# TensorE transposes y of the last four tiles in place of a trip through memory, with four changes of order

## The chip, the cores and the metric

The kernel runs on the eight cores of one Trainium2 chip. Each core works on its own two sequences of 1024 tokens and never speaks to another. The time is device microseconds of one execution, that of the slowest core, and lower is better. A core has a matmul engine (TensorE, PE in the rows), a vector engine (VectorE, DVE), an activation engine (ScalarE, ACT), GpSimd (POOL) and SyncE (SP), which here only starts DMA transfers. Each engine works through its own instructions in order, and semaphores tie the engines together.

## The reference, cut to what matters

One layer of linear attention and one gated feed-forward layer that mixes each token with the one before it, each with a residual and a layer norm behind it. x is 16 x 1024 x 512 in float32.

```python
q, k, v = split(x @ Wqkv.T + bqkv, 3)
q, k = rope(rmsnorm(q, gq)), rope(rmsnorm(k, gk))        # 16 heads of 32
qf, kf = relu(q), relu(k)
vk = einsum('bhlp,bhld->bhpd', [v, 1], kf)
res = einsum('bhpd,bhld->bhlp', vk, qf)
attn = res[..., :-1] / (res[..., -1:] + 1e-6)
y = layernorm(x + rmsnorm(attn @ Wout.T + bout, gout))

y_prev = [0, y[:, :-1]]                                  # the token before
xr = mu_r * y + (1 - mu_r) * y_prev
xk = mu_k * y + (1 - mu_k) * y_prev
out = sigmoid(xr @ W_r.T) * (square(relu(xk @ W_k.T)) @ W_v.T)
return layernorm(y + out)
```

## The kernel before

**Tiles and slots.** A core has 2048 tokens: 16 tiles of 128 tokens, 8 tiles to a sequence, and 8 mixing blocks of two tiles (BT = 2). The program is a list of slots s = 0 to 32, and every engine walks it in its own loop. In slots 0 to 15 tile s gets its k, q and v products. The attention output of tile n = s - 9 (ATTN_LAG) is made in slots 9 to 24: q is divided by its denominator on VectorE, transposed by TensorE into the bank psum_t (q_transposes), split by ScalarE (q_high) and VectorE (q_low), and multiplied (o_product, into psum_o, where ScalarE's o_bias has put the bias first). One slot later y of that tile is finished (o_norm, h_stats, y_write). From slot 16 (MIX_START) on, block b takes slots 16 + 2b and 17 + 2b: key_product, receptance_product for its two tiles, then value_product for its two tiles. In the second half of a slot pair the other engines prepare the mixing inputs of block b + 1.

**Every product is three.** Operands are split into a high part (ScalarE) and a remainder (VectorE or GpSimd), and TensorE does hi x hi, hi x lo, lo x hi (lines 414, 416, 417). mixed_high and mixed_low make such parts of the mixing inputs, key_act and key_low those of the squared keys, mix_w_low those of the weights.

**How y turns round.** The mixing products need y with channels on the partitions. VectorE transposes a tile in 32 x 32 squares (y_transpose, line 1079, into y_blocks), SP stores it to memory in four DMAs (y_leave, line 315, into y_mid), and fetches it back in four DMAs with the squares at their places (y_return, line 333, into yT). ScalarE's before_part (line 770) multiplies yT of the token before by 1 - mu, and VectorE's mixed (line 1099) adds mu times yT of the token itself; mixed_high, mixed_low and the key product follow. token_before on GpSimd copies the last column of the block before.

**The order on SP.** SP's transfers stand in one queue in the order of its loop, and each is held back by its own waits. In slot 16 that order is: the weights of W_v, the residual rows of tile 7, then

```python
                if within(s - Y_LAG, TILES) is not None:
                    y_leave(s - Y_LAG)
                if s == MIX_START:
                    for t in range(BT):
                        y_return(BT + t)
```

so tile 4 leaves (Y_LAG is 12) before tiles 2 and 3, which are block 1, come back. y_leave(t) waits until VectorE has transposed tile t.

**The order on ScalarE in slot 17.** q_high(8), then before_part(1, 0 to 3), which waits for the eight fetches of tiles 2 and 3, then o_bias(8).

Of the kernel before, what the change touches and what calls it, by code (L numbers as in the profile page):

```python
# [31 lines left out]
P = 128  # L32
# [19 lines left out]
def postnorm_layer(nc, x, x_T, w_kqv, b_kqv, g_kq, w_out, b_out, g_out, w_ffn, mu_rk,  # L52
# [12 lines left out]
    BT = 2  # L65
# [11 lines left out]
    LAST = TILES - 1  # L77
    HALVES = [slice(0, D // 2), slice(D // 2, D)]
# [31 lines left out]
    with ctx:  # L110
# [139 lines left out]

        d_yb, y_out, y_back = sem("d_yb"), sem("y_out"), [sem("y_back0"), sem("y_back1")]
# [39 lines left out]
        def _(sp):  # L291
# [64 lines left out]
            for s in range(SLOTS):  # L356
# [25 lines left out]
                if within(s - Y_LAG, TILES) is not None:  # L382
                    y_leave(s - Y_LAG)
# [17 lines left out]
        def _(pe):  # L401
# [197 lines left out]
            for s in range(MIX_START, SLOTS - 1):  # L599
# [11 lines left out]
                elif not second:  # L611
# [20 lines left out]
        def _(act):  # L632
# [124 lines left out]

            def before_part(b, i):

                c = i % KC  # L760
                if i == 0:
                    act.wait_ge(y_back[b % 2], Y_BACK * (b // 2 + 1))
# [72 lines left out]
            for s in range(1, MIX_START):  # L835
# [26 lines left out]
                if s == TB + 1:  # L862
# [3 lines left out]
                    for c in range(KC):  # L866
                        fold_high(0, c)
                if s > 1:
# [5 lines left out]
                if n is not None:  # L874
# [9 lines left out]
            for s in range(MIX_START, SLOTS - 1):  # L884
# [23 lines left out]
                elif not second:  # L908
# [14 lines left out]
                    if attn_tile(s + 1) is None:  # L923
                        if m is not None:
                            y_write(m)
                        z_write(BT * b - 1)
                    gate_of(BT * b)
                else:
                    if n is not None:
# [11 lines left out]
                    if b + 1 < BLOCKS:  # L941
                        mixed_high(b + 1, 0)
                        for i in range(KC, KC + 2):
                            before_part(b + 1, i)
                        mixed_high(b + 1, 1)
                        for i in range(KC + 2, 2 * KC):
                            before_part(b + 1, i)
                    gate_of(BT * b + 1)
                    if key_mix_ahead(b + 1):
# [17 lines left out]
        def _(dve):  # L967
# [204 lines left out]
            for s in range(1, MIX_START):  # L1172
# [29 lines left out]
                if n is not None:  # L1202
# [7 lines left out]
            for s in range(MIX_START, SLOTS):  # L1210
                n, m = attn_tile(s), tail_tile(s)
                b, second = mix_slot(s)
                if s == MIX_START:
# [11 lines left out]
                    y_transpose(s - Y_LAG)  # L1225
# [3 lines left out]
                    for i in range(PAIRS):  # L1229
                        key_low(0, i)  # L1230
                        for c in (2 * i, 2 * i + 1):
                            mix_w_low(val_hi, val_lo, val_stage, a_val, d_val, c)
                elif b == BLOCKS:
                    last_stats()
                    last_write()
                elif not second:
# [11 lines left out]
                    if n is None and s - Y_LAG < TILES:  # L1248
# [7 lines left out]
                    if n is not None:  # L1256
# [261 lines left out]
```

## Time and profile before

| | us |
|---|---|
| median of 3 runs (356.61 to 356.78) | 356.71 |
| the profiled execution | 356.95 |
| span of its slowest core (core 5) | 355.2 |
| spans of the eight cores | 352.4 to 355.2 |
| TensorE busy in that span | 341.9 |
| VectorE busy | 271.8 |
| ScalarE busy | 227.0 |
| GpSimd busy | 174.2 |

The mean granted clock of TensorE lies between 0.994 and 0.998 of full speed on all cores. How to read the rows further down: a timeline row is the start in us from the span's start, the length in us, the engine, the line in the kernel, the operation with output <- input, and how many were merged; in brackets the time that the engine stood idle before it, with the instruction that ended the idle time. The ends of matmuls are modelled, so a record of TensorE is longer than its place in the queue; the distance from start to start is what one costs. "area" is one large buffer that many tiles share: yT, the mixing inputs, z and the gates lie in it.

### The profile page before, as it was taken

The page shows a single profiled execution, that of the slowest core. Times are in us where ns is not written, and L with a number is a line of the kernel's source. Part 1 is how long each engine was busy: PE and PEld are TensorE (multiplying, and loading weights), DVE is VectorE, ACT ScalarE, POOL GpSimd, SP SyncE. Part 2 cuts the span into 40 slices and gives each one's busy share as a digit, 9 for nine tenths or more (in the row PEclk, how much of TensorE's full clock was granted, in tenths as well). Part 3 has the DMA queues.
Part 4 walks back from the last instruction along what each step waited for, and adds up shares of the span by engine and source line. Part 5 has one row for each costly group of instructions (what it writes and reads, how often), then busy time and mean ns, then how long its engine had stood idle before and what let it go on. Part 6 is the DMA issues. An engine that isn't in the chain of part 4 may idle for free.

```text
span 355.2 us, 6463 instructions; the slowest of 8 cores (352.4 to 355.2 us)
## 1 busy us (share of the span) xinstructions
PE 341.9 (96%) x2167; PEld 283.1 (80%) x2167; DVE 271.8 (77%) x472; ACT 227.0 (64%) x463; POOL 174.2 (49%) x279
## 2 busy tenths in 40 slices
PE   8999999999999999999999999999999999989992
PEld 6787888888678888888777798898988989878872
DVE  3668765555889788886889999999999576584735
ACT  4766656567665566655779667577677775565641
POOL 2026754544316676557655358284583675132411
PEclk9999999999999999999999999999999999999998
DMA  7996000111102222136514143441434323332011
GB/s 167 326 309 206 31 32 30 31 30 61 59 1 61 59 62 57 33 80 116 173 53 77 43 76 89 115 109 37 111 93 108 87 72 88 90 85 68 31 47 72
DMA packets 54947, 30.84 MB, mean 87 GB/s; under 512 B 35585, under 2 KB 44417, under 8 KB 54914
## 3 DMA queue, kind: packets, MB, share of 16 engines
q1 hardware_dynamic: 54770, 30.29, 31.8%
q8 instruction: 17, 0.28, 0.3%
q14 instruction: 16, 0.13, 0.1%
q10 hardware_dynamic: 144, 0.13, 0.1%
HBM read 22.03 MB, written 8.39 MB: 86 GB/s over the span
## 4 chain that ended last, share of the span: by engine, by line
PE 40%; DVE 26%; issue 14%; POOL 5%; SPq 5%; DMA 5%; ACT 3%; DVEq 0%; POOLq 0%; ACTq 0%
DVE area L1099 4%; DMA y_mid<-y_blocks 4%; PE psum_v L414 4%; DVE stats L1067 4%; PE psum_v L416 3%; PE psum_v L417 3%; PE psum_q L414 3%; PE psum_q L416 3%; PE psum_k L414 3%; PE psum_k L416 3%; PE psum_q L417 3%; PE psum_k L417 3%; SPq L333 3%; DVE q_prod L1031 2%; DVE area_r L1111 2%
## 5 line engine op out<-in xcount | busy, mean ns | idle before, releaser
L1290 POOL TENSOR_TENSOR area<-area 128x256 f32<-128x256 f32 x32 | 24.1, 774 | 48.4 <-DVE area L1001 48.4
L1347 POOL TENSOR_SCALAR var_eps<-mean_var 128x1 f32<-128x1 f32 x31 | 10.9, 351 | 65.5 <-DVE mean_var L1069 64.8
L414 PE MATMUL psum_q<-wa_hi,key_hi 128*128 128x256 f32 x128 | 36.9, 288 | 2.1 <-DVE wa_lo L1106 2.1
L414 PE MATMUL psum_v<-wa_hi,area_r 128*128 128x512 f32 (+1 forms) x92 | 36.7, 398 | 0.0
L417 PE MATMUL psum_q<-wa_hi,key_lo 128*128 128x256 f32 x128 | 36.2, 283 | 0.0
L416 PE MATMUL psum_q<-wa_lo,key_hi 128*128 128x256 f32 x128 | 36.2, 283 | 0.0
L416 PE MATMUL psum_v<-wa_lo,area_r 128*128 128x512 f32 (+1 forms) x92 | 35.5, 386 | 0.0
L417 PE MATMUL psum_v<-wa_hi,area_r 128*128 128x512 f32 (+1 forms) x92 | 35.5, 386 | 0.0
L1384 POOL TENSOR_TENSOR wa_lo<-area,wa_hi 128x512 fp32r<-128x512 f32 x16 | 23.1, 1465 | 20.1 <-ACT wa_hi L782 20.1
L770 ACT ACTIVATE area<-area,mu_rest 128x256 f32<-128x256 f32 x56 | 24.5, 500 | 10.6 <-DMA area<-y_mid 10.6
L1290 POOL TENSOR_TENSOR q_ring<-area 128x256 f32<-128x256 f32 x32 | 24.1, 774 | 14.5 <-DVE area L1001 14.5
L1099 DVE SCALAR_TENSOR_TENSOR area<-area,mu 128x256 f32<-128x256 f32 x64 | 26.2, 472 | 3.1 <-ACT area L770 3.1
L1342 POOL TENSOR_TENSOR h_sum<-h_sum,x_res 128x512 f32<-128x512 f32 x16 | 23.0, 1437 | 10.9 <-DVE h_sum L1062 10.9
L782 ACT ACTIVATE wa_hi<-area 128x512 fp32r<-128x512 f32 x32 | 19.6, 624 | 12.4 <-DVE area L1099 12.4
L414 PEld LDWEIGHTS psum_q<-wa_hi,key_hi 128*128 128x128 f32 x128 | 24.5, 191 | 3.4 <-issue 2.3
L414 PE MATMUL psum_o<-fold_hi,qT_hi 128*128 128x512 f32 x64 | 25.7, 401 | 0.7 <-DVE qT_lo L1056 0.7
L414 PE MATMUL psum_k<-wa_hi,area_r 128*128 128x512 f32 x64 | 25.2, 394 | 0.6 <-DVE wa_lo L971 0.6
L414 PE MATMUL psum_q<-wa_hi,area_r 128*128 128x512 f32 x64 | 25.3, 395 | 0.0
L416 PE MATMUL psum_o<-fold_lo,qT_hi 128*128 128x512 f32 x64 | 25.0, 390 | 0.0
L416 PE MATMUL psum_k<-wa_lo,wa_hi 128*128 128x512 f32 x64 | 25.0, 390 | 0.0
L417 PE MATMUL psum_o<-fold_hi,qT_lo 128*128 128x512 f32 x64 | 24.9, 390 | 0.0
L414 PE MATMUL psum_k<-wa_hi 128*128 128x512 f32 x64 | 24.9, 390 | 0.0
(188 smaller groups left out, 1038.1 us busy)
## 6 DMA issues: line engine op xcount, KB each, us to landing
area<-x_T SPq DMA_DIRECT2D x16, 256.0 KB, 2.7
x_res<-x SPq DMA_DIRECT2D x16, 256.0 KB, 3.5
y_mid<-y_blocks SPq DMA_DIRECT2D x64, 64.0 KB
area<-y_mid SPq DMA_DIRECT2D x64, 64.0 KB, 2.8
out<-area SPq DMA_DIRECT2D x15, 256.0 KB, 2.8
y<-w_kqv SPq DMA_DIRECT2D x8, 256.0 KB, 6.9
y<-w_ffn SPq DMA_DIRECT2D x6, 256.0 KB, 8.1
q_ring<-w_kqv SPq DMA_DIRECT2D x4, 256.0 KB, 8.2
```

The source lines that it names most:

```text
L333: sp.dma_start(yT[:, b % 2, :, first:first + SQ_SIDE], y_mid[t, g].rearrange("j f (c t) -> (j f) c t", t=SQ_SIDE)).then_inc(y_back[b % 2], 16)
L414: nc.tensor.matmul(psum, lhs_hi(c), rhs_hi(c), start=(c == 0 and not onto), stop=False, skip_group_check=onto)
L416: nc.tensor.matmul(psum, lhs_hi(c), rhs_lo(c), start=False, stop=False, skip_group_check=onto)
L417: last = nc.tensor.matmul(psum, lhs_lo(c), rhs_hi(c), start=False, stop=(c == KC - 1), skip_group_check=onto)
L770: nc.scalar.activation((mix_k, mix_r)[i // KC][:, c], yT[:, b % 2, c, 0:BLK], ACT.Copy, scale=mu_rest[:, 1 - i // KC, c:c + 1]).then_inc(a ...
L782: nc.scalar.activation(hi[:, c:c + 2], mix[:, c:c + 2], ACT.Copy).then_inc(a_m, 1)
L1067: nc.vector.bn_stats(stats[:, place, 0, :], src).then_inc(stats_done, 1)
L1099: nc.vector.scalar_tensor_tensor(out=mix, in0=y_part, scalar=mu[:, 1 - i // KC, c:c + 1], in1=rest, op0=ALU.mult, op1=ALU.add).then_inc(d_ ...
L1290: last = nc.gpsimd.tensor_tensor(parts[0][:, :, side], parts[1][:, :, side], parts[2][:, :, 1 - side], ALU.add)
L1342: nc.gpsimd.tensor_tensor(h_sum[:, n % 2, :], h_sum[:, n % 2, :], x_res[:, n % 2, :], ALU.add) \
L1347: nc.gpsimd.tensor_scalar(var_eps[:, place, n:n + 1], mean_var[:, place, n, 1:2], LN_EPS, None, ALU.add).then_inc(eps_added, 1)
L1384: nc.gpsimd.tensor_tensor(xr_lo[:, c], mix_r[:, c], f32(xr_hi[:, c]), ALU.subtract).then_inc(p_ml, 1)
```

## The change

For tiles 12 to 15 (PE_FROM on; blocks 6 and 7) y is no longer transposed on VectorE and sent through memory. TensorE transposes it in four instructions per tile into psum_t, which is free once the last q is through it, and ScalarE copies the bank into yT (y_take). Sets for tiles 12 and 13 stand in slot 25, for 14 in slot 26, for 15 in slot 27. Four changes of order go with it: in slot 9 q_high and q_low stand ahead of the biases and of q_gain; in slot 16 y_transpose(4) stands at the end of VectorE's list; from slot 24 on ScalarE's mixed_high(b + 1, 0) and (b + 1, 1) stand around z_write in the first slot of a block; in the last block z_write stands behind the second key_act.

```diff
+    PE_FROM = TILES - 2 * BT
...
-                if within(s - Y_LAG, TILES) is not None:
+                if within(s - Y_LAG, PE_FROM) is not None:
                     y_leave(s - Y_LAG)
...
-                if s > MIX_START and within(s - Y_LAG, TILES) is not None:
+                if s > MIX_START and within(s - Y_LAG, PE_FROM) is not None:
...
+            def y_transposes(t):
+
+                pe.wait_ge(a_yw, t + 1)
+                if t == PE_FROM:
+                    pe.wait_ge(d_qT, TILES)
+                need(pe, a_yT, t - PE_FROM)
+                for c in range(KC):
+                    last = nc.tensor.transpose(chunks(psum_t)[:, c], y[:, t % Y_RING, c * P:(c + 1) * P], ident[:, :])
+                last.then_inc(t_yT, 1)
...
                     receptance_product(BT * b)
+                    if b == 5:
+                        y_transposes(14)
...
+                    if b == 4:
+                        y_transposes(12)
                     value_product(BT * b)
+                    if b == 4:
+                        y_transposes(13)
+                    elif b == 5:
+                        y_transposes(15)
...
+            def y_take(t):
+                b, i = divmod(t, BT)
+                act.wait_ge(t_yT, t - PE_FROM + 1)
+                act.wait_ge(d_m, 2 * KC * (b - 1))
+                if i == 0:
+
+                    act.wait_ge(p_c, b)
+                nc.scalar.activation(yT[:, b % 2, :, 1 + i * P:1 + (i + 1) * P], chunks(psum_t), ACT.Copy) \
+                    .then_inc(a_yT, 1)
...
                     for c in range(KC):
                         fold_high(0, c)
+                    q_high(n)
...
-                if n is not None:
+                if n is not None and s != TB + 1:
                     q_high(n)
...
-                    z_write(BT * b - 2)
+                    if b < BLOCKS - 1:
+                        z_write(BT * b - 2)
                     key_act(b, 1)
+                    if b == BLOCKS - 1:
+                        z_write(BT * b - 2)
...
+                        if b + 1 < BLOCKS:
+                            mixed_high(b + 1, 0)
                         z_write(BT * b - 1)
+                        if b + 1 < BLOCKS:
+                            mixed_high(b + 1, 1)
                     gate_of(BT * b)
+                    if b == 5:
+                        y_take(14)
...
+                if s == TB + 1:
+                    q_low(n)
                 q_gain(s)
...
-                    y_transpose(s - Y_LAG)
                     fold_low(1)
...
                         for c in (2 * i, 2 * i + 1):
                             mix_w_low(val_hi, val_lo, val_stage, a_val, d_val, c)
+                    y_transpose(s - Y_LAG)
```

**VectorE in slot 16.** Before, the transpose of y tile 4 stands behind the remainders of W_r (L976) and ahead of the four parts of fold_lo (L1020):

```order
L976 TENSOR_TENSOR wa_lo<-q_ring,wa_hi 128x512 x2
L1079 STREAM_TRANSPOSE y_blocks<-y 128x4x4x32
L1020 TENSOR_TENSOR fold_lo<-psum_k0,fold_hi 128x512
L1020 TENSOR_TENSOR fold_lo<-psum_kv,fold_hi 128x512
L1020 TENSOR_TENSOR fold_lo<-psum_v,fold_hi 128x512
```

In the changed kernel it stands behind the two key_low (L1163) and the remainders of W_v (L1028), at the end of the slot; the next row, o_norm, belongs to slot 17:

```order
L1163 TENSOR_TENSOR area_r<-area,area_r 128x512
L1028 TENSOR_TENSOR wa_lo<-area,wa_hi 128x512 x2
L1163 TENSOR_TENSOR area_r<-area,area_r 128x512
L1028 TENSOR_TENSOR wa_lo<-area,wa_hi 128x512 x2
L1131 STREAM_TRANSPOSE y_blocks<-y 128x4x4x32
L1114 SCALAR_TENSOR_TENSOR h_sum<-psum_o,rms,gain_o 128x512
```

It moved back by 13 rows.

**SP in slots 16 and 17.** In the changed kernel the order there is as before: the weights of W_v, the residual rows of tile 7, the four stores of tile 4 (y_mid<-y_blocks), the eight fetches of tiles 2 and 3 (area<-y_mid), the residual rows of tile 8, the four stores of tile 5:

```order
L373 DMA area<-w_ffn 128x512 x4
L377 DMA x_res<-x 128x512
L318 DMA y_mid<-y_blocks 4x32x128 x4
L336 DMA area<-y_mid 128x4x32 x8
L377 DMA x_res<-x 128x512
L318 DMA y_mid<-y_blocks 4x32x128 x4
```

Nothing moved here; the rows are shown for what the stores and the fetches stand behind.

**ScalarE in slots 24 and 25 (block 4).** Before, y_write(14) and z_write(7) (both L802) stand together, then the gate (L798), then mixed_high (L782) between the last four before_part (L770):

```order
L770 ACTIVATE area<-area,mu_rest 128x256 x4
L802 ACTIVATE y<-h_sum,shift,inv_std 128x512
L802 ACTIVATE area<-area,shift,inv_std 128x512
L798 ACTIVATE area<-psum_k0 128x512
L782 ACTIVATE wa_hi<-area 128x2x256
L770 ACTIVATE area<-area,mu_rest 128x256 x2
L782 ACTIVATE wa_hi<-area 128x2x256
L770 ACTIVATE area<-area,mu_rest 128x256 x2
L798 ACTIVATE area<-psum_k1 128x512
```

In the changed kernel mixed_high is L816, before_part L804, the gate L832, and the two y_take are L786:

```order
L804 ACTIVATE area<-area,mu_rest 128x256 x4
L836 ACTIVATE y<-h_sum,shift,inv_std 128x512
L816 ACTIVATE wa_hi<-area 128x2x256
L836 ACTIVATE area<-area,shift,inv_std 128x512
L816 ACTIVATE wa_hi<-area 128x2x256
L832 ACTIVATE area<-psum_k0 128x512
L786 ACTIVATE area<-psum_t 128x4x128
L804 ACTIVATE area<-area,mu_rest 128x256 x4
L832 ACTIVATE area<-psum_k1 128x512
L786 ACTIVATE area<-psum_t 128x4x128
```

The two mixed_high went ahead of the gate, one on each side of z_write, and a copy of psum_t came in behind each gate.

## Rows read from the trace of the kernel before

**Rows 1.** The page, part 1: busy us, share of the span, instructions.
```profile
PE 341.9 (96%) x2167; PEld 283.1 (80%) x2167; DVE 271.8 (77%) x472; ACT 227.0 (64%) x463; POOL 174.2 (49%) x279
```

**Rows 2.** Timeline of SP's queue in slots 16 and 17.
```profile
187.25 2.25 SPq L315 DMA_DIRECT2D y_mid<-y_blocks  x4
189.63 5.16 SPq L333 DMA_DIRECT2D area<-y_mid  x8
```

**Rows 3.** Timeline of VectorE in slot 16.
```profile
186.52 0.70 DVE L1079 STREAM_TRANSPOSE y_blocks<-y 128x512 f32<-128x512 f32 x1
...
192.36 0.69 DVE L1111 TENSOR_TENSOR area_r<-area,area_r 128x512 fp32r<-128x512 f32 x1
...
195.98 0.74 DVE L1062 SCALAR_TENSOR_TENSOR h_sum<-psum_o,rms,gain_o 128x512 f32<-128x512 f32 x1
```

**Rows 4.** Timeline of ScalarE in slots 16 and 17.
```profile
191.64 0.62 ACT L793 ACTIVATE area<-area 128x512 f32<-128x512 f32 x1
...
197.46 1.71 ACT L770 ACTIVATE area<-area,mu_rest 128x256 f32<-128x256 f32 x4 [2.56 <-DMA area<-y_mid]
199.07 0.58 ACT L653 ACTIVATE psum_o<-bias_o 128x512 f32<-128x512 f32 x1
```

**Rows 5.** Timeline of TensorE in slot 17, receptance of tile 1 and output of tile 8.
```profile
199.54 0.39 PE L417 MATMUL psum_k<-wa_hi,wa_lo 128*128 128x512 f32 x1
199.80 0.47 PE L414 MATMUL psum_o<-fold_hi,qT_hi 128*128 128x512 f32 x1
```

**Rows 6.** Timeline of TensorE in slot 24, transposes of q tile 15 between two products.
```profile
274.13 0.39 PE L417 MATMUL psum_v<-wa_hi,area_r 128*128 128x512 f32 x1
274.36 0.60 PE L501 MATMUL psum_t<-ident,q_scaled 128*128 128x128 f32 x4
274.71 0.36 PE L414 MATMUL psum_q<-wa_hi,key_hi 128*128 128x256 f32 x1
```

**Rows 7.** Timeline of all engines at the last tile.
```profile
348.33 0.28 PE L417 MATMUL psum_v<-wa_hi,area_r 128*128 128x256 f32 x1
...
349.43 0.41 DVE L1136 TENSOR_TENSOR area<-psum_v,area 128x256 f32<-128x256 f32 x1
```

**Rows 8.** Windows at the end: length, busy us of five engines, granted clock, DMA, GB/s.
```profile
352.50:353.00 0.50, 0.00 (x0) 0.00 (x0) 0.00 (x0) 0.00 (x0) 0.00 (x0) 0.50 0.00 0
```

**Rows 9.** Timeline of TensorE at the start, core 5.
```profile
3.23 2.33 PE L555 MATMUL psum_t<-ones_r 128*128 128x512 f32 x5
...
7.07 0.73 PE L561 MATMUL psum_t<-ones_r 128*128 128x512 f32 x2
```

**Rows 10.** The same on core 3.
```profile
4.89 0.39 PE L405 MATMUL psum_k<-fold_hi,ones_r 128*128 128x512 f32 x1
```

**Rows 11.** Timeline of all engines in slot 9.
```profile
99.35 0.58 ACT L653 ACTIVATE psum_o<-bias_o 128x512 f32<-128x512 f32 x1
...
100.16 0.39 PE L417 MATMUL psum_v<-wa_hi,area_r 128*128 128x512 f32 x1
...
100.48 0.69 DVE L1056 TENSOR_TENSOR qT_lo<-psum_t,qT_hi 128x512 fp32r<-128x512 f32 x1 [1.16 <-ACT qT_hi L756]
...
101.22 0.50 PE L414 MATMUL psum_o<-fold_hi,qT_hi 128*128 128x512 f32 x1 [0.68 <-DVE qT_lo L1056]
```

**Rows 12.** Timeline of TensorE in blocks 6 and 7.
```profile
312.29 0.36 PE L414 MATMUL psum_q<-wa_hi,key_hi 128*128 128x256 f32 x1 [1.30 <-DVE wa_lo L1106]
...
313.51 0.39 PE L414 MATMUL psum_q<-wa_hi,key_hi 128*128 128x256 f32 x1 [0.28 <-DVE wa_lo L1106]
...
329.97 0.35 PE L414 MATMUL psum_q<-wa_hi,key_hi 128*128 128x256 f32 x1 [0.24 <-DVE wa_lo L1106]
...
341.37 0.50 PE L414 MATMUL psum_kv<-wa_hi,area_r 128*128 128x512 f32 x1 [0.76 <-DVE area_r L1111]
```

**Rows 13.** Timeline of ScalarE in blocks 5 and 7.
```profile
308.00 1.71 ACT L770 ACTIVATE area<-area,mu_rest 128x256 f32<-128x256 f32 x4 [4.39 <-DMA area<-y_mid]
...
338.03 0.82 ACT L802 ACTIVATE area<-area,shift,inv_std 128x512 f32<-128x512 f32 x1 [2.37 <-POOL shift L1355]
```

More of the change, by code:

```diff
@@ L249, in postnorm_layer @@
         p_ve, p_is, p_sh, a_yw = sem("p_ve"), sem("p_is"), sem("p_sh"), sem("a_yw")
+        t_yT, a_yT = sem("t_yT"), sem("a_yT")
         d_yb, y_out, y_back = sem("d_yb"), sem("y_out"), [sem("y_back0"), sem("y_back1")]
@@ L761, in before_part @@
                 if i == 0:
-                    act.wait_ge(y_back[b % 2], Y_BACK * (b // 2 + 1))
+                    if BT * b < PE_FROM:
+                        act.wait_ge(y_back[b % 2], Y_BACK * (b // 2 + 1))
+                    else:
+                        act.wait_ge(a_yT, BT * (b + 1) - PE_FROM)
                     act.wait_ge(p_c, b + 1)
@@ L925, in _ @@
                             y_write(m)
+                        if b + 1 < BLOCKS:
+                            mixed_high(b + 1, 0)
                         z_write(BT * b - 1)
+                        if b + 1 < BLOCKS:
+                            mixed_high(b + 1, 1)
                     gate_of(BT * b)
-                else:
+                    if b == 5:
+                        y_take(14)
+                else:
+                    if b == 4:
+                        y_take(12)
                     if n is not None:
@@ L941, in _ @@
                     if b + 1 < BLOCKS:
-                        mixed_high(b + 1, 0)
+                        if n is not None:
+                            mixed_high(b + 1, 0)
                         for i in range(KC, KC + 2):
                             before_part(b + 1, i)
-                        mixed_high(b + 1, 1)
+                        if n is not None:
+                            mixed_high(b + 1, 1)
                         for i in range(KC + 2, 2 * KC):
@@ L948, in _ @@
                     gate_of(BT * b + 1)
+                    if b == 4:
+                        y_take(13)
+                    elif b == 5:
+                        y_take(15)
                     if key_mix_ahead(b + 1):
@@ L1200, in _ @@
                     h_stats(m)
+                if s == TB + 1:
+                    q_low(n)
                 q_gain(s)
-                if n is not None:
+                if n is not None and s != TB + 1:
                     q_low(n)
@@ L1247, in _ @@
                         h_stats(m)
-                    if n is None and s - Y_LAG < TILES:
+                    if n is None and s - Y_LAG < PE_FROM:
                         y_transpose(s - Y_LAG)
@@ L1255, in _ @@
                             mixed(b + 1, i)
-                    if n is not None:
+                    if n is not None and s - Y_LAG < PE_FROM:
                         y_transpose(s - Y_LAG)
@@ L1274, in _ @@
                         mixed_low(b + 1, 1)
-                    if s - Y_LAG < TILES:
+                    if s - Y_LAG < PE_FROM:
                         y_transpose(s - Y_LAG)
@@ L1362, in token_before @@
                 need(pool, d_m, 2 * KC * (b - 1))
-                if b > 0:
+                if b > 0 and BT * (b - 1) < PE_FROM:
                     pool.wait_ge(y_back[(b - 1) % 2], Y_BACK * ((b + 1) // 2))
+                elif b > 0:
+                    pool.wait_ge(a_yT, BT * b - PE_FROM)
                 if b % SEQ_BLOCKS == 0:
```

## Prediction

> **What bounds the kernel now.** I read the page first, then the waits and the timelines of the three stretches that the change touches. On the page TensorE is busy for 96% of the span [rows 1]: nearly the whole program is one queue of matmuls, a microsecond taken from another engine is worth nothing unless a matmul was waiting for it, and every wait put in front of a matmul is paid in full. So I look for three things: the waits in front of matmuls that the change takes away, what it adds to TensorE's queue, and the waits that it makes.
>
> The stretch that matters most is the one in which the first mixing block (slots 16 and 17) hands over to the second. SP works through its queue in the order of the code. There it sends y tile 4 out to memory, and only behind that does it fetch tiles 2 and 3 back: the four stores start at 187.25, right after VectorE's transpose of tile 4 (186.52, 0.70 long), and the eight fetches start at 189.63 and take 5.16 to issue [rows 2, 3]. ScalarE waits 2.56 us for these fetches at 197.46, in front of the first four products for block 1, and the bias into psum_o stands right behind them in its queue, at 199.07 [rows 4]. TensorE's output product of tile 8 needs that bias. It starts at 199.80, while the matmul before it starts at 199.54 [rows 5]; at the spacing of 0.23 us that such matmuls keep (274.13 to 274.36 [rows 6]) it could have started at 199.77. The slack of this whole chain is 0.03 us.
>
> **The moved transpose (slot 16): a stall.** The change puts y_transpose(4) behind fold_low, the query scaling, both key_low and the four weight remainders of W_v. SP's order isn't touched, so y_return(2) and y_return(3) still stand behind y_leave(4), which waits for that transpose. In the trace VectorE finishes the last of those instructions at 195.98 [rows 3]. With the transpose gone from ahead of them they could all move up by at most its 0.63, to 195.35. But key_low at 192.36 [rows 3] needs the square whose record ends at 192.26 (191.64 plus 0.62 [rows 4]), so almost nothing moves: I take 195.91 as the start of the transpose against 186.52, which is 9.39 later. From there all that follows is a chain of fixed steps (stores, fetches, landing, four products, bias), and since the slack was 0.03, the output product starts 9.39 later. Queued behind it on TensorE is everything that is left; nothing there can go ahead, as its queue is in order. Queued behind ScalarE's wait are the mixing inputs of block 1, but those have the output product and a value product (24 matmuls of 0.23, 5.5 us) as cover. On SP the residual load of tile 8 is queued behind the fetches; it is used after the output product, so it is covered too. Whatever the move gives to the products ahead of the stall only makes the stall longer: nothing. Bounds: 8.8 to 9.4.
>
> **The clock.** TensorE then stands still for more than 9 us. What a pause of that size costs, this trace doesn't show in the middle. It shows the end, where the last matmul is over at 348.61 [rows 7] and the granted clock reads 0.50 from 352.5 on [rows 8], which is 1.2 of 2.4 GHz; and it shows the start, where nine matmuls of 512 columns take from 3.23 to 7.07, so 0.43 each, 0.20 more than the 0.23 of later ones [rows 9]. With the four before 3.23 and the first of the pair at 7.07, core 5 has issued 14 at the slow pace, core 3 nine at most (its pace is the fast one by 4.89 [rows 10]). So the price lies between nothing and 14 x 0.20 = 2.8 us. I take 2.2, between the two cores, as nearest to the start's rows. The Trainium skill's page "TensorE: Matmul & The Clock Gate" (Part 1, the HAM clock gate) says that the slow clock is the default and that activity lifts it, so that a pause brings it back; the trace's end agrees with that, and by it the whole sum would keep this term.
>
> **The order in slot 9: a gain.** The matmul of v tile 9 at 100.16 is the last before the output product of tile 0, which could follow at 100.39 and starts at 101.22, with a recorded wait for qT_lo [rows 11]. VectorE had waited 1.16 for qT_hi, which ScalarE made only after two biases. VectorE was free at 99.32 (100.48 less 1.16), after a q_gain that now stands behind; with q_high ahead of the biases and q_low ahead of q_gain, qT_lo is done around 99.4. The other input is the bias at 99.35, done at 99.93 [rows 11], also before 100.39. So 0.83 goes. q_gain comes 0.6 later, but VectorE loses its wait of 1.16 there, so all behind it comes sooner. TensorE has no other wait up to slot 16, so the 0.83 arrives there, and the stall starts and ends 0.83 earlier: net 9.39 - 0.83 = 8.56. Bounds for this term: 0 to 0.83.
>
> **The transposes on TensorE and the end: a gain.** From block 6 on TensorE waits in the old kernel. The key product of block 6 starts at 312.29 after 1.30 idle and waits again at 313.51 (0.28); block 7 does the same at 329.97 (0.24, and 0.28 in the middle), and the value product of tile 14 waits 0.76 at 341.37 [rows 12]. Together 2.86. A record ends 0.16 after the next could have started (0.39 long at a spacing of 0.23), which makes 3.66 for five waits, and each restart costs about 0.1: 4.1 us. The first four have one cause: ScalarE waits for y from memory, 4.39 at 308.00 [rows 13]. The fifth is z_write, which waits 2.37 for GpSimd at 338.03 [rows 13] in front of the second key_act; the change puts it behind. I expect all five to go.
>
> For it TensorE gets 16 transposes of 128x128. The nearest row is that of q, with the same operation, type and bank: four start at 274.36 and the next product at 274.71 [rows 6]. That is 0.35, or 0.60 by the length of the record; I take 0.44, since the first matmul behind them is also a little slow, so 4 x 0.44 = 1.76 (1.4 to 2.4). The Trainium skill's "VectorE: DVE Perf Modes" (The three transpose paths) speaks against this edit: it gives 390 ns for one 128x128 bf16 transpose on TensorE. By that figure 16 would be 6.2 us, and the forecast 4.5 later; the row of this kernel decides, with 0.11 for one.
>
> The four copies on ScalarE (about 0.6 each, as the bias in [rows 11]) lie in its wait of 4.39. The four transposes that VectorE loses, with SP's 32 transfers, ended on no matmul except through that memory trip. The stats of tile 14 also come sooner: VectorE's second half of the last tile starts 0.82 after TensorE's end (348.61 to 349.43 [rows 7]); with the stats out of the way it starts at once, which gives about 0.8 more. So the end gains 4.1 - 1.76 + 0.8 = 3.1 us (bounds 1.7 to 3.5: transposes at 0.60 and no gain in the tail, or transposes at 0.35).
>
> **The sum.** The profiled execution took 356.95 us, a span of 355.2 and 1.75 around it; it is 0.24 above the median of 356.71. 356.95 + 8.56 + 2.2 - 3.1 = 364.6; on the median's scale 364.3 us, 2.1% slower.
>
> **The rivals.**
> *The stall doesn't come* (faster). It would take SP to fetch tiles 2 and 3 without waiting for tile 4's transpose, or ScalarE's wait to be covered. The kernel is slower by the sum only if the transpose is late by more than about 3.9 us (3.1 + 0.83); below that the gains win. Against it: SP's rows follow the code's order and start 0.03 after the transpose, and the slack is 0.03. Then 356.7 - 0.83 - 3.1 = 352.8. Chance 0.06.
> *The stall comes, the clock costs nothing.* TensorE resumes at 2.4 GHz: 362.1. For it: no row shows a slow matmul after a pause in the middle. Against: the end's 0.50. Chance 0.10.
> *The memory trip goes, but the end gains nothing.* The second set of transposes of a block waits until ScalarE has copied the first out of the one bank, and its copies stand behind z_write, which waits for GpSimd. If this, or dearer transposes, eats all of it: 367.4; up to 369 if the old waits stay as well. For it: GpSimd's 2.37 at 338.03. Against: a value product or a receptance product lies between the two sets (12 matmuls of 0.23, 2.7 us). The figure of the Trainium skill's "VectorE: DVE Perf Modes" (The three transpose paths) would lead here too. Chance 0.09.
> *The forecast itself*: stall, slow clock and a better end, 363.2 to 365.4. Chance 0.72; 0.03 for what I haven't thought of.
>
> **How the numbers follow.** The likeliest case gives 364.3. The range 361.4 to 366.8 takes in the second rival, the bounds of the stall and the clock, and half of the third. What a measurement of this kernel can tell from no change is 0.2%, 0.7 us; only the first rival ends below, and hardly anything ends within: faster 0.06, same 0.02, slower 0.92.
>
> **What would show it.** Right: y_mid's stores for tile 4 start about 195.8 instead of 187.25; ScalarE waits some 11 us for y_mid before its four products; TensorE stands idle for about 9.4 us before psum_o, and the granted clock falls to 0.50 there, with matmuls 0.43 apart behind it; the idle of 0.68 in slot 9 is gone; psum_t gets y four times and the key products of blocks 6 and 7 follow without a wait. Wrong: SP's fetches of tiles 2 and 3 start near 189 as before, or the output product waits for something else, or the matmuls behind the pause keep 0.23.

## The result and the profile after

The changed kernel takes 366.02 us (median; 365.85 to 366.49) where the kernel before takes 356.78 beside it: a ratio of 1.0256, with a 95% interval of 1.0232 to 1.028. One of the five executions of each kernel fell into a slower state of the chip (388.56 and 398.33) and is left out of the range and of the ratio. The prediction was 364.3: the direction is as forecast, and 1.7 us are left to explain. The profiled execution took 365.85, with spans of 362.0 to 363.9 and a mean granted clock of 0.981 to 0.985, where it was 0.994 to 0.998.

The page of the changed kernel: part 1 answers to [rows 1], and of part 2 the row of TensorE and that of its clock, 9.1 us a digit.

```profile
PE 344.0 (95%) x2183; PEld 285.9 (79%) x2183; DVE 269.2 (74%) x468; ACT 230.9 (63%) x467; POOL 173.6 (48%) x279
...
PE   7998999999999999999998099999999999999993
...
PEclk9999999999999999999999679999999999999998
```

Three neighbouring slices hold the story: TensorE stands at 8 and then at 0, and from the slice of that 0 on the clock stands at 6 and then 7. So the timeline of slots 16 and 17 comes next, engine by engine: VectorE, SP, ScalarE and TensorE, as in [rows 2 to 5]. (Lines of the changed kernel are 3 higher on SP and TensorE, 21 to 34 on ScalarE, 52 on VectorE.)

```profile
195.84 0.71 DVE L1131 STREAM_TRANSPOSE y_blocks<-y 128x512 f32<-128x512 f32 x1
```

```profile
196.58 2.24 SPq L318 DMA_DIRECT2D y_mid<-y_blocks  x4
198.94 5.16 SPq L336 DMA_DIRECT2D area<-y_mid  x8
```

```profile
206.80 1.71 ACT L804 ACTIVATE area<-area,mu_rest 128x256 f32<-128x256 f32 x4 [12.03 <-DMA area<-y_mid]
208.41 0.58 ACT L674 ACTIVATE psum_o<-bias_o 128x512 f32<-128x512 f32 x1
```

```profile
199.36 0.39 PE L420 MATMUL psum_k<-wa_hi,wa_lo 128*128 128x512 f32 x1
...
209.14 0.77 PE L417 MATMUL psum_o<-fold_hi,qT_hi 128*128 128x512 f32 x1 [9.39 <-ACT psum_o L674]
209.70 0.63 PE L419 MATMUL psum_o<-fold_lo,qT_hi 128*128 128x512 f32 x1
210.13 0.63 PE L420 MATMUL psum_o<-fold_hi,qT_lo 128*128 128x512 f32 x1
...
213.97 0.40 PE L420 MATMUL psum_o<-fold_hi,qT_lo 128*128 128x512 f32 x1
214.21 0.40 PE L417 MATMUL psum_v<-wa_hi,area_r 128*128 128x512 f32 x1
```

Read from the top, this is one chain: the transpose of tile 4 is done at 196.55, the stores follow at 196.58, the fetches of tiles 2 and 3 behind them, ScalarE waits 12.03 for those, the bias stands behind its four products, and TensorE stands idle for 9.39. Behind the pause the starts are 0.43 apart, up to 213.97, and 0.24 from there on. The windows of the same stretch (length, busy us of five engines, granted clock, DMA, GB/s) say why:

```profile
202.00:203.00 1.00, 0.00 (x0) 0.00 (x0) 0.00 (x0) 0.00 (x0) 0.00 (x0) 1.00 0.57 88
203.00:204.00 1.00, 0.00 (x0) 0.00 (x0) 0.00 (x0) 0.00 (x0) 0.00 (x0) 0.86 0.68 107
204.00:207.00 3.00, 0.00 (x0) 0.00 (x0) 0.00 (x0) 0.20 (x1) 0.00 (x0) 0.50 0.64 143
...
214.00:215.00 1.00, 1.00 (x6) 0.82 (x5) 1.00 (x3) 0.59 (x3) 0.00 (x0) 1.00 0.34 102
```

The granted clock falls from 1.00 to 0.50 (1.2 of 2.4 GHz) while TensorE stands still, and eleven matmuls go at the slow pace before it is back. The output product takes 5.07 from its first start to the next product's (209.14 to 214.21), where it took 2.84 (199.80 [rows 5] to 202.64): the clock costs 2.23.

In slot 9 the wait of 0.68 of [rows 11] is gone; the output product follows 0.23 behind the matmul before it:

```profile
100.76 0.39 PE L420 MATMUL psum_v<-wa_hi,area_r 128*128 128x512 f32 x1
100.99 0.39 PE L417 MATMUL psum_o<-fold_hi,qT_hi 128*128 128x512 f32 x1
```

All that TensorE still waited for in the whole program, by the view of waits (total, times, longest):

```profile
PE psum_o L417 <- ACT psum_o L674: 9.4, 1, 9.4
PE psum_k L417 <- DVE wa_lo L1023: 1.8, 1, 1.8
PE psum_q L565 <- POOL ones_r L1444: 1.4, 1, 1.4
PE psum_kv L452 <- ACT area L740: 1.0, 1, 1.0
PE psum_kv L417 <- DVE wa_lo L1028: 0.4, 1, 0.4
PE psum_t L471 <- ACT area L786: 0.2, 1, 0.2
```

None of the waits of [rows 12] is in it. One small one is new: the fourth set of transposes (a set is the four of one tile) waits 0.18 for ScalarE's copy of the third. The second row is the start of the program, where this core waited longer than the one profiled before (0.6 in that row there). It reaches the transposes of q tile 0 at 97.80 instead of 97.19; but the mean over the eight cores is 97.04, and 96.96 before, so this late start is one core's and not the change's. The timeline at TensorE's end, beside [rows 7]:

```profile
358.09 0.28 PE L420 MATMUL psum_v<-wa_hi,area_r 128*128 128x256 f32 x1
```

```profile
358.41 0.42 DVE L1188 TENSOR_TENSOR area<-psum_v,area 128x256 f32<-128x256 f32 x1
```

VectorE starts 0.32 after the last matmul does, where it was 1.10 (348.33 to 349.43 [rows 7]).

**The balance of the profiled executions.** From the transposes of q tile 0 in slot 9 (97.19 before, 97.80 after) to the output product of tile 8 (199.80, 209.14): 102.61 and 111.34, so +8.73. From there to the key product of block 4 (274.71 [rows 6], 286.32): +2.27. From there to TensorE's end (348.61, 358.37): 73.90 and 72.05, so -1.85. From that end to the span's (6.59, 5.53): -1.06. With the late start, +0.61, and 0.2 more outside the span that is 8.9, which is 365.85 - 356.95.

### The profile page after: what moved, and what is told of

Its sections match the earlier page's. It is cut to its first block, busy times and chain, and to the rows that moved or that the text cites. A ratio compares the mean times of both kernels' runs of the same rounds, so it can differ in the third digit from the quotient of the medians.

```text
span 363.9 us, 6463 instructions; the slowest of 8 cores (362.0 to 363.9 us)
## 1 busy us (share of the span) xinstructions
PE 344.0 (95%) x2183; PEld 285.9 (79%) x2183; DVE 269.2 (74%) x468; ACT 230.9 (63%) x467; POOL 173.6 (48%) x279
## 4 chain that ended last, share of the span: by engine, by line
PE 72%; issue 10%; DVE 5%; POOL 5%; ACT 4%; SPq 2%; DMA 1%; POOLq 0%; ACTq 0%; DVEq 0%
PE psum_q L420 7%; PE psum_q L419 7%; PE psum_q L417 7%; PE psum_k L420 6%; PE psum_k L419 6%; PE psum_k L417 6%; PE psum_v L417 5%; PE psum_v L419 5%; PE psum_v L420 5%; PE psum_o L417 4%; PE psum_o L419 4%; PE psum_o L420 4%; PE psum_t L514 2%; POOL area L1344 1%; PE psum_kv L452 1%
## 5 line engine op out<-in xcount | busy, mean ns | idle before, releaser
L1401 POOL TENSOR_SCALAR var_eps<-mean_var 128x1 f32<-128x1 f32 x31 | 9.9, 318 | 68.9 <-DVE mean_var L1121 67.8
L417 PE MATMUL psum_o<-fold_hi,qT_hi 128*128 128x512 f32 x64 | 26.6, 415 | 9.4 <-ACT psum_o L674 9.4
L804 ACT ACTIVATE area<-area,mu_rest 128x256 f32<-128x256 f32 x56 | 24.3, 501 | 12.0 <-DMA area<-y_mid 12.0
L1440 POOL TENSOR_TENSOR wa_lo<-area,wa_hi 128x512 fp32r<-128x512 f32 x16 | 22.0, 1392 | 16.1 <-ACT wa_hi L816 16.1
L1163 DVE TENSOR_TENSOR area_r<-area,area_r 128x512 fp32r<-128x512 f32 x16 | 14.4, 901 | 19.4 <-ACT area L827 19.4
L417 PE MATMUL psum_k<-wa_hi,area_r 128*128 128x512 f32 x64 | 25.3, 395 | 1.8 <-DVE wa_lo L1023 1.8
L419 PE MATMUL psum_o<-fold_lo,qT_hi 128*128 128x512 f32 x64 | 25.9, 405 | 0.0
L420 PE MATMUL psum_k<-wa_hi,area_r 128*128 128x512 f32 x64 | 25.0, 390 | 0.0
```

What stands on the lines that cost most here:

```text
L417: nc.tensor.matmul(psum, lhs_hi(c), rhs_hi(c), start=(c == 0 and not onto), stop=False, skip_group_check=onto)
L419: nc.tensor.matmul(psum, lhs_hi(c), rhs_lo(c), start=False, stop=False, skip_group_check=onto)
L420: last = nc.tensor.matmul(psum, lhs_lo(c), rhs_hi(c), start=False, stop=(c == KC - 1), skip_group_check=onto)
L804: nc.scalar.activation((mix_k, mix_r)[i // KC][:, c], yT[:, b % 2, c, 0:BLK], ACT.Copy, scale=mu_rest[:, 1 - i // KC, c:c + 1]).then_inc(a ...
L1163: nc.vector.tensor_tensor(uT_lo[:, 2 * i:2 * i + 2], act_u[:, i], f32(uT_hi[:, 2 * i:2 * i + 2]), ALU.subtract).then_inc(d_ul, 1)
L1401: nc.gpsimd.tensor_scalar(var_eps[:, place, n:n + 1], mean_var[:, place, n, 1:2], LN_EPS, None, ALU.add).then_inc(eps_added, 1)
```

## The experiments

Ratios are to the kernel before, timed beside each; where kernels of different comparisons stand side by side, the ratios are what compares.

**The transpose put back, all else as changed.**

```diff
+                    y_transpose(s - Y_LAG)
                     fold_low(1)
...
-                    y_transpose(s - Y_LAG)
```

> The changed kernel with one line moved back: y_transpose(4) stands again ahead of fold_low in slot 16; the rest of the change stays. Queue theory (SP's fetches of tiles 2 and 3 wait behind the store of tile 4, so ScalarE's bias and TensorE's output product of tile 8 come late, and the pause costs the clock as well): the idle of 9.4 us and the twelve slow matmuls (2.2 us) go, 366.0 - 9.4 - 2.2 = 354.4 us, faster than the kernel before by about 2.4. End theory (the rival: the loss comes from the transposes on TensorE and the new order of blocks 4 to 7): it stays near 366. VectorE theory (the second rival: the late transpose holds up VectorE's own work of slot 17, not SP's fetches) also gives 354.4 here.

354.04 us, 0.9905 (0.9887 to 0.9922). One moved line is worth 3.5% of the kernel, and without it the rest of the change is a gain of 1%. ScalarE's wait is back at its old size, and TensorE's wait for psum_o is gone:

```profile
197.09 1.71 ACT L804 ACTIVATE area<-area,mu_rest 128x256 f32<-128x256 f32 x4 [2.36 <-DMA area<-y_mid]
```

This kernel is called the base from here on.

**The move alone, in the kernel before.** There the same two lines are exchanged the other way, and nothing else is changed.

> The kernel before with only y_transpose(4) moved to the end of VectorE's list in slot 16. Queue theory: a pause of 9.4 us ahead of the output product of tile 8, then about 2.2 for slow matmuls: 356.8 + 9.4 + 2.2 = 368.4 us. End theory: no change, 356.8. VectorE theory: as the queue theory, 368.

366.92 us, 1.0268 (1.025 to 1.0287): the move alone makes the kernel as slow as the whole change. It is 1.5 us less than expected (2.1 by the ratio, as the kernel before took 357.61 in this comparison), and the view of waits says why:

```profile
PE psum_o L414 <- ACT psum_o L653: 9.5, 1, 9.5
...
PE psum_q L414 <- DVE wa_lo L1106: 0.3, 1, 0.3
```

The key products of blocks 6 and 7 waited 2.1 us in four pieces before (1.30, 0.28, 0.24 and 0.28 [rows 12]), here 0.3 in one. While TensorE stands still, the memory trips of y catch up somewhat: ScalarE waits 3.36 for tiles 12 and 13, where it waited 4.39 [rows 13]. A stall early and a wait late aren't two terms to be added.

**The transpose late, but the fetches ahead of it in SP's queue.**

```diff
-                if within(s - Y_LAG, PE_FROM) is not None:
-                    y_leave(s - Y_LAG)
                 if s == MIX_START:
                     for t in range(BT):
                         y_return(BT + t)
+                if within(s - Y_LAG, PE_FROM) is not None:
+                    y_leave(s - Y_LAG)
```

> The changed kernel with y_transpose(4) still at the end of VectorE's list, but SP's two y_return of slot 16 ahead of its y_leave(4). Queue theory: the fetches start near 176 and no longer wait, ScalarE's wait for y_mid goes, no pause: 354.4 us as with the transpose put back, or a little better. VectorE theory: the transpose is as late as in the changed kernel, so it stays near 366. End theory: near 366.

353.74 us, 0.9901 (0.9885 to 0.9917). The transpose runs as late as in the changed kernel (195.52) and costs nothing. SP's queue, and ScalarE, which finds its input there:

```profile
175.51 6.85 SPq L336 DMA_DIRECT2D area<-y_mid  x8
196.26 2.32 SPq L318 DMA_DIRECT2D y_mid<-y_blocks  x4
```

```profile
194.33 1.71 ACT L804 ACTIVATE area<-area,mu_rest 128x256 f32<-128x256 f32 x4
```

So what cost 12 us was neither VectorE's order nor tile 4's lateness; nobody needed tile 4 yet. It was the fetch of two other tiles, which stood behind its stores in the queue.

**The pause filled.** In the changed kernel TensorE multiplies constants into the idle bank psum_t where it would stand still.

```diff
+                if n == TB:
+                    for _ in range(36):
+                        nc.tensor.matmul(psum_t[:, :], ones_r[:, 0:P], ones_r[:, :], start=True, stop=True)
```

> The changed kernel with 36 more matmuls of 512 columns (constants into the bank psum_t, used by nothing) between the two waits of the output product of tile 8, so that TensorE works through some 8.2 of the 9.4 us pause. If the pause also costs the clock: the granted clock stays at 1.00, the twelve matmuls behind it are 0.23 apart, and the time is 366.0 - 2.2 = 363.8 us. If the slow matmuls come from something else, or the clock does not matter: 366.0, or more by what the added matmuls take.

363.21 us, 1.016 (1.0142 to 1.0178), 2.8 us less than the changed kernel's median (by the ratios 0.96%, 3.4 us, with some 1.1 to either side). Timeline and window:

```profile
199.17 8.36 PE L521 MATMUL psum_t<-ones_r 128*128 128x512 f32 x36
208.78 0.47 PE L417 MATMUL psum_o<-fold_hi,qT_hi 128*128 128x512 f32 x1 [1.25 <-ACT psum_o L677]
```

```profile
204.00:208.00 4.00, 3.53 (x16) 2.60 (x14) 1.01 (x3) 1.56 (x4) 0.00 (x0) 1.00 0.40 98
```

The output product starts no earlier, but the clock stays at 1.00 and its matmuls are 0.23 apart. From there to the key product of block 4 all eight cores take 74.88 to 74.95, as in the kernel before (74.79 to 74.91), where those of the changed kernel take 76.57 to 77.74. Work whose result nobody uses made the kernel faster: the clock's share of the loss is shown.

**The base once more, and with one part undone each.** The second comparison holds the base again.

> The kernel with the transpose put back once more, as the base beside which the three others of this comparison are read: the ratio of 0.990 to the kernel before, as in the first comparison (354.0 against 357.6), within 0.2%, by every theory.

353.59 us, 0.9908 (0.9894 to 0.9922), as the first time.

*Without slot 9's order* (q_high behind the biases and q_low behind q_gain again).

> The kernel with the transpose put back, and slot 9's order undone: q_high of tile 0 behind the two biases, q_low behind q_gain; the rest as in the base. Prediction's term: the wait of 0.83 at slot 9 is back and is paid in full, so 354.8. Rival: the lead from slot 9 is lost again at slot 15 and 16, where ScalarE waits for GpSimd's shift ahead of y_write (in the profile of the changed kernel the lead was 0.41 ahead of it and 0.03 behind it): then this kernel is as fast as the base, 354.0 to 354.2, and shows no wait of ScalarE ahead of y_write at 173.

354.73 us, 0.9937 (0.9925 to 0.995): 0.29%, 1.0 us worse than the base. The wait is back, and TensorE's distance from the transposes of q tile 0 to its end is 1.04 longer (249.63 and 248.59). The lead isn't lost on the way.

```profile
101.56 0.50 PE L417 MATMUL psum_o<-fold_hi,qT_hi 128*128 128x512 f32 x1 [0.68 <-DVE qT_lo L1107]
```

*Without z_write's order in the last block.*

```diff
-                    if b < BLOCKS - 1:
-                        z_write(BT * b - 2)
+                    z_write(BT * b - 2)
                     key_act(b, 1)
-                    if b == BLOCKS - 1:
-                        z_write(BT * b - 2)
```

> The kernel with the transpose put back, and the last block's z_write again ahead of the second key activation. Prediction's term: ScalarE waits for GpSimd there, about 2.4, and the value product of tile 14 waits about 0.76 plus 0.16 and a restart of 0.1, so 1.0 slower than the base: 355.0. Rival, the wait was only there because block 7 had been late (y from memory) and GpSimd is in time now or later still: no change, 354.0; if GpSimd is relatively later because TensorE comes earlier, the wait grows, 355.5 to 356.5.

353.63 us, 0.9911 (0.9897 to 0.9925): nothing. Ahead of key_act as in [rows 13], z_write now waits for nobody, and VectorE's last half starts 0.32 after the last matmul (345.80), as in the changed kernel:

```profile
333.35 0.61 ACT L827 ACTIVATE area<-area 128x512 f32<-128x512 f32 x1
333.87 0.80 ACT L836 ACTIVATE area<-area,shift,inv_std 128x512 f32<-128x512 f32 x1
...
346.12 0.42 DVE L1185 TENSOR_TENSOR area<-psum_v,area 128x256 f32<-128x256 f32 x1
```

*Without the transposes on TensorE* (y of the last four tiles through memory again; the orders stay).

```diff
-    PE_FROM = TILES - 2 * BT
+    PE_FROM = TILES
...
-                    if b == 5:
-                        y_transposes(14)
```

and so for the other three sets and for the four y_take.

> The kernel with the transpose put back (354.0 in the first comparison, ratio 0.990), but y of the last four tiles goes through memory as in the kernel before, with no transposes of y on TensorE; slot 9's order and z_write's order in the last block stay changed. Theory of the prediction's sum: the transposes remove the four waits for y from memory (about 3.0 of the 4.1, z_write's being the fifth), cost 1.8 to 2.3, and shorten the tail by 0.8 to 1.06; this kernel gets the waits and the longer tail back and saves the transposes: 1.7 to 2.0 slower than the base, 355.8 to 356.0. Rival, the transposes bring nothing (their cost eats the waits, and the shorter tail comes from the orders): 354.0, the same as the base. Rival, the memory trip delays more because TensorE now reaches blocks 6 and 7 earlier: 3 to 4 slower, 357 to 358.

352.9 us, 0.9881 (0.9867 to 0.9895): faster than the base by 0.27%, 0.7 us; the two intervals only just meet. None of the three theories had that sign. ScalarE still waits for y from memory, nearly as long as in [rows 13], but what TensorE needs, the rounding of the mixing inputs by mixed_high (wa_hi), comes right behind its four products now; the timelines of ScalarE and of TensorE:

```profile
306.74 1.71 ACT L796 ACTIVATE area<-area,mu_rest 128x256 f32<-128x256 f32 x4 [3.33 <-DMA area<-y_mid]
308.36 0.61 ACT L808 ACTIVATE wa_hi<-area 128x512 fp32r<-128x512 f32 x1
```

```profile
327.99 0.36 PE L417 MATMUL psum_q<-wa_hi,key_hi 128*128 128x256 f32 x1 [0.80 <-DVE wa_lo L1142]
```

Before, the first wa_hi came 2.80 after the products' start (310.80 against 308.00), here 1.62 (308.36 against 306.74): z_write and the gate's copy, which stood ahead of it, now stand behind. Block 6 starts without a wait, block 7 waits 0.80. From the key product of block 4 to its end TensorE takes 71.22, the base 72.06, the kernel before 73.90. These are the profiled cores, the slowest of each run; over the eight cores it is 70.06 to 71.86 here, 72.04 to 72.09 in the base and 72.11 to 74.00 before. So every core gains on the base, though where y goes through memory the cores differ.

**What the early rounding is worth.** mixed_high(b + 1, 0) and (b + 1, 1) round the mixing inputs of the next block's key product. (The expectations recorded for this comparison call these parts weights; they are inputs.) In two kernels they go back to the second slot of the block, behind the gate's copy and among the last four before_part; first in the base, then in the kernel without transposes.

```diff
-                        if b + 1 < BLOCKS:
-                            mixed_high(b + 1, 0)
                         z_write(BT * b - 1)
-                        if b + 1 < BLOCKS:
-                            mixed_high(b + 1, 1)
...
-                        if n is not None:
-                            mixed_high(b + 1, 0)
+                        mixed_high(b + 1, 0)
...
-                        if n is not None:
-                            mixed_high(b + 1, 1)
+                        mixed_high(b + 1, 1)
```

> The base (transpose put back, 353.6, ratio 0.991) with one more order undone: in blocks 5 and 6 ScalarE rounds the first two weight chunks of the next block (mixed_high 0 and 1) where it did in the kernel before, behind the mixing inputs, not ahead of z_write; y of the last four tiles still by TensorE. Theory of redundancy: the early weights alone end most of the old waits, and so would the early y alone, so with y by TensorE the late weights cost nothing: 353.6 to 354.2. Theory that the order does it all and the transposes nothing: the key products of blocks 6 and 7 wait again for wa_lo, 2 to 3 us, 355.6 to 356.6.

353.94 us, 0.9886 (0.9872 to 0.99). No key product waits, so with y by TensorE the early rounding brings nothing. By TensorE's times it even costs 0.39 (71.67 from the key product of block 4 to the end, on every one of the eight cores): without it ScalarE copies the third set in time, and the wait in front of the fourth is gone. The intervals of the two ratios overlap, so the times alone don't show that.

> No transposes of y on TensorE and the two weight chunks late, as in the kernel before: what is left of the change is slot 9's order and z_write's place in the last block. Theory that the order of the weights took away most of the old waits: the four waits of the key products are back (about 2.7 more than with the memory trip and early weights, 352.9): 355.4 to 356.0, which is the kernel before less 1.0 to 1.1 for slot 9. Rival, the waits ended through z_write's order or through slot 9's lead: 353 to 354.

354.87 us, 0.9921 (0.9906 to 0.9936): 2.8 us faster than the kernel before, by the orders of slot 9 and of z_write alone. The first theory had 1.0 to 1.1. The rival's number is met (354.0 where the kernel before takes 356.8), but not by its reason: the waits of the key products are back. What went is z_write's wait; the view of waits, ScalarE, and VectorE at the end:

```profile
PE psum_q L417 <- DVE wa_lo L1136: 2.8, 4, 1.6
```

```profile
338.10 0.80 ACT L828 ACTIVATE area<-area,shift,inv_std 128x512 f32<-128x512 f32 x1
```

```profile
347.47 0.42 DVE L1166 TENSOR_TENSOR area<-psum_v,area 128x256 f32<-128x256 f32 x1
```

The value product of tile 14 takes 2.88 instead of 3.94 (with the length of its last record), and VectorE starts 0.32 after the last matmul (347.15) instead of 1.10. With the 1.0 of slot 9 that comes to the 2.8. So the shorter tail doesn't need the transposes. It doesn't need z_write's order either: where only that was undone, the value product took 2.88 and the tail 0.32 as well. Each of the two is enough here.

**Only the last two tiles by TensorE.** PE_FROM is TILES - BT; the sets and copies of tiles 12 and 13 are dropped from the base.

> The base with only the last two tiles' y (14 and 15) by TensorE and ScalarE; tiles 12 and 13 take the memory trip again. If a set of transposes costs TensorE 0.5 to 0.6 and the memory trip costs block 6 nothing once the weights are early (no wait of its key product in the kernel with the memory trip), two sets less save 1.0 to 1.15 against the base: 352.5. Rival, the cost is not in the transposes but in what stands behind the trip: the same as with four tiles, 353.6.

358.23 us, 0.9998 (0.9984 to 1.0012): the whole gain of the base is gone, by neither theory. ScalarE and TensorE, and two windows:

```profile
306.64 1.71 ACT L800 ACTIVATE area<-area,mu_rest 128x256 f32<-128x256 f32 x4 [3.41 <-DMA area<-y_mid]
...
310.48 0.58 ACT L782 ACTIVATE area<-psum_t 128x512 f32<-128x512 f32 x1
```

```profile
311.21 1.09 PE L471 MATMUL psum_t<-ident,y 128*128 128x128 f32 x4 [2.93 <-ACT area L782]
311.95 0.78 PE L417 MATMUL psum_v<-wa_hi,area_r 128*128 128x512 f32 x1
312.52 0.63 PE L419 MATMUL psum_v<-wa_lo,area_r 128*128 128x512 f32 x1
```

```profile
310.00:311.00 1.00, 0.00 (x0) 0.00 (x0) 0.86 (x2) 1.00 (x4) 0.00 (x0) 0.64 0.56 213
311.00:312.00 1.00, 0.79 (x5) 0.82 (x5) 0.93 (x3) 1.00 (x4) 0.00 (x0) 0.50 0.14 49
```

The copy of tile 14 stands behind ScalarE's wait for tiles 12 and 13 from memory; the next set waits 2.93 for the bank, a value product is behind it, and the clock falls again: that product takes 5.23 to the next one's start, where it took 2.86 in the base. It is the prediction's third rival, in a kernel that keeps half the memory trip.

**A faster version: tile 15 leaves before tile 14 comes back.** This is the kernel without transposes, with one more order, on SP, and a semaphore of its own for the stores of tile 15 (not shown).

```diff
+                    if s - Y_LAG == LAST:
+                        y_return(LAST - 1)
+                    if s - Y_LAG != LAST - 1:
-                    y_return(s - Y_LAG)
+                        y_return(s - Y_LAG)
```

> The fastest so far (memory trip, early weights, 352.9, ratio 0.988), and in SP's queue the stores of tile 15 go out ahead of the fetches of tile 14, with a semaphore of their own; nothing else changes. In the profile of that kernel the stores of tile 15 start at 314.42, 2.9 after VectorE's transpose is done (310.85 plus 0.71), and the block 7 key product waits 0.8 and 0.2 at 327.2, 1.5 us with the longer records. Queue theory: the stores start at about 311.6, the last fetches 3 us earlier, and the wait goes: 351.4 (0.984). Rival, the fetches of tile 14, now behind the stores, land later and both tiles are needed together: nothing gained, 352.9; or the wait only gets shorter, 352.2.

352.59 us, 0.9844 (0.9828 to 0.986), the fastest kernel here. SP's queue, and ScalarE in front of block 7, where it waits 0.78 instead of 3.99:

```profile
312.79 2.21 SPq L318 DMA_DIRECT2D y_mid<-y_blocks  x4
315.12 5.26 SPq L339 DMA_DIRECT2D area<-y_mid  x8
```

```profile
322.88 1.71 ACT L802 ACTIVATE area<-area,mu_rest 128x256 f32<-128x256 f32 x4 [0.78 <-DMA area<-y_mid]
```

Block 7's key product starts without a wait for its inputs on the profiled core. Block 6's waits 0.7 and 0.2 there; four of the eight cores have no such wait at all.

## Why the prediction was right, and where it was wrong

**The stall: right.** The transpose was said to start at 195.91, less slot 9's 0.83, so at 195.08. It starts at 195.84, or at 195.23 without this core's late start; that the row reads so close to 195.91 is chance. From the transpose to the output product it is 13.30, and 13.28 before (186.52 to 199.80): the chain of fixed steps. The output product comes 8.73 later with slot 9's gain taken off (8.56 said). All of it hangs on SP's queue, as the kernel with the fetches first shows.

**The clock: right**, 2.23 by the matmuls' distances (2.2 said), and gone when the pause is filled. The rule of the Trainium skill, "TensorE: Matmul & The Clock Gate" (Part 1, the HAM clock gate), that the slow clock is the default and activity lifts it, agrees with the 0.50 in the pause and the 1.00 of the filled one. By the same page of the Trainium skill, in its part on HAM oscillation, a wait for a DMA brings the slow clock back in the middle of a kernel. The trace agrees: behind the pause of 9.39 stands ScalarE's wait of 12.03 for a DMA, and the clock in it is 0.50.

**Slot 9: right**, with a small miss in size. From the transposes of q tile 0 the product starts 3.19 later instead of 4.03, 0.84 where 0.83 was said. At the end it is 1.04, and 1.0 by the times, above the upper bound of 0.83. In this step the prediction had no term for the slow restart behind the wait: the second matmul follows the first after 0.34 (101.22 to 101.56) instead of 0.23.

**The end: right in its sum, incomplete in its causes.** 2.9 us came where 3.1 were said. The waits were sized well: the base with late rounding waits for nothing there, takes 71.67, and 1.92 of it are its transposes; 73.90 less 69.75 is 4.15 where 4.1 was said. A set of transposes costs 0.48 (two sets make key product 4 to 5 longer by 0.96, 20.42 against 19.46), so the four cost 1.92 where 1.76 was said. The wait for ScalarE's copy, 0.39, was left to a rival, and the end behind TensorE gave 1.06 where 0.8 was said. The sum is as close as it is because these last two misses partly cancel. By the 390 ns that the Trainium skill's "VectorE: DVE Perf Modes" (The three transpose paths) gives for one bf16 transpose, a set would cost 1.56, as an estimate; 0.12 for each float32 one was measured here.

The weak step is "The transposes on TensorE and the end: a gain". It gave four of the five waits to the memory trip alone and the fifth to z_write alone, and had no term for the early rounding. The transposes do end the four waits, as it said; but the early rounding, in the same change, ends most of them too. The four kernels with and without each tell it apart (ratios to the kernel before, from two comparisons; slot 9 and z_write are in all of them):

| | late rounding | early rounding |
|---|---|---|
| y through memory | 0.9921 | 0.9881 |
| y by TensorE | 0.9886 | 0.9908 |

Either part alone gains 0.35 to 0.4%, both together 0.1%: they remove the same waits, and the transposes charge TensorE 1.92 for it. In the company of the early rounding they are a loss of 0.7 us (0.9894 to 0.9922 beside 0.9867 to 0.9895, in one comparison). ScalarE waited longest for y, but what TensorE waited for was the rounding that stood further *behind* that wait, and it could be moved past z_write and the gate's copy.

**The sum.** 1.7 us short of the median. In the profiled executions 1.2 of it has a place: 0.6 a late start of the core, 0.2 outside the span, 0.24 in stall and clock, 0.19 at the end. The rest is between executions.

**The rivals.** That the stall might not come was given a small chance because the slack was 0.03, rightly. That the clock would cost nothing is refuted by the 2.23. The third, a set that waits for ScalarE's copy, was there in small (0.18) and full-grown in the kernel with two tiles.

## What to carry to other kernels

Before you move an instruction because its result isn't needed yet, look at what stands behind its consumer in every in-order queue: here the store of a tile that nobody waited for held back the fetch of two tiles that were needed. When a wait is to be removed, ask first which instructions behind the waiting one the critical engine needs, and whether these can pass ahead of the others there; here that was cheaper than removing the cause, and once it was done the other was a loss. And test the parts of a change that aim at the same waits separately, since their gains don't add up.

## What the runs showed that I had not expected

A pause of 2.93 us was enough for the slow clock: 0.64 and then 0.50 in the windows of the kernel with two tiles, and 2.4 us more for the product behind it. The other cores of that execution show that the length of the pause doesn't decide alone. On core 3 a pause of 2.06 brought the clock to 0.50 and the product to 4.42; on core 0 a pause of 2.49 left the clock at 1.00 and the product at 2.86. Three of the eight cores kept the clock (pauses of 1.82, 2.00 and 2.49), five lost it (2.06 to 3.45).

```profile
310.45 0.70 PE L471 MATMUL psum_t<-ident,y 128*128 128x128 f32 x4 [2.06 <-ACT area L782]
```

The old wait of 1.30 in front of block 6 [rows 12] left the clock alone:

```profile
312.00:313.00 1.00, 0.71 (x6) 0.74 (x6) 0.37 (x2) 1.00 (x3) 0.00 (x0) 1.00 0.00 0
```

So a wait of some 3 us cost the profiled core nearly twice its length here, and 36 matmuls of constants, whose result nobody uses, paid for themselves in a pause of 9.
